# Three classes of slots: an own tile works on four of six slot tiles, and its third product reads stored, fetched rows

## The chip, the cores and the metric

The kernel runs on the 8 cores of one Trainium2 chip, each with the same program and its own part of the nodes. The metric is the device time of the slowest core in microseconds. Engines are named as in the profile: PE (TensorE), DVE (VectorE), ACT (ScalarE), POOL (GpSimd), SP (SyncE, which here only issues transfers).

## The reference, cut to what matters

Four layers on 2048 nodes of 512 values, each as a residual under a layernorm. `adj` is sparse and symmetric, with a full diagonal; each node has about four neighbours beside itself.

```python
def _act_quant(x, alpha, b):
    n = float(2 ** b - 1)
    return jnp.round(jnp.minimum(x / alpha, 1.0) * n) / n * alpha

def _L2_gnn_ref(input, adj, adj_scaling_factor, weight, wgt_alpha, act_alpha, act_alpha2):
    ...
    support = jax.nn.relu(jnp.matmul(x / act_delta, weight_q / wgt_delta) * act_delta * wgt_delta)
    support_q = _act_quant(support, act_alpha2, bit)
    output = jnp.matmul(adj / adj_scaling_factor, support_q / support_delta)
    return output * adj_scaling_factor * support_delta

def _L3_gnn_ref(sent_embed, adj_tensor, W_q, b_q, W_k, b_k, W_v, b_v):
    q, k, v = (sent_embed @ W.T + b for W, b in ...)
    spare_z = scale * (q @ k.T) * adj_tensor
    spare_z = jnp.where(spare_z == 0.0, -10000.0, spare_z)
    return jax.nn.relu(jax.nn.softmax(spare_z, axis=1) @ v)

x = _layernorm(x + _L0_gnn_ref(x, adj, adj))
x = _layernorm(x + _L1_gnn_ref(x, adj, ...))
x = _layernorm(x + _L2_gnn_ref(x, adj, ...))
x = _layernorm(x + _L3_gnn_ref(x, adj, ...))
```

`_L0_gnn_ref` multiplies x twice by (normalised) adjacency matrices. A layer's value at a node hangs on the node's neighbours alone: for a core's 256 own nodes, the last layer needs x3 (what the third layer gives) at these nodes and their neighbours only.

## The kernel before, in words

Nodes are cut into 16 tiles of 128 (T = 16). A core turns the order of the nodes so that its own are the first two tiles (OWN = 2). The work of `structured` (line 175) goes in stages:

1. *First and second product*: the adjacency as a pattern B of zeros and ones (fp16, in SBUF, all 16 x 16 tiles), times v1 and then v2, each a pair of a high and a low fp16 half. A tile of a product is 32 matmuls of 512 columns on PE (16 tiles x 2 halves; lines 1419 and 1438). In the second, the loop over m = 0 to 15 has on PE `product`, two steps behind it `turn_q` (transposes), and `support(m)` (line 1471: 4 matmuls of 512 columns), and on DVE `summed_up` (line 932), moments (924, 925), checks of the adjacency's rows (878) and the support's rounding, whose low half is `v3_low(m)`.
2. *The choice of slots*, within that loop from m = CHOICE_AT = 11 on: which of the other 1792 nodes are neighbours of own ones. PE counts them (`neighbours`), ranks them (`places`), DVE compares 14 columns of places with the slot numbers (`choice`, line 991, in two batches of 7), PE turns that into node numbers and scales d (`d_slots`, line 1499). A neighbour gets the next free of 6 x 128 slots: CT = 8 tiles, two own ones and six slot tiles.
3. *Third products* for the 8 tiles. For a slot tile POOL fetches rows of adjT by node number (`gather`, line 520, 1 MB) and of x2 (`x2_again`, line 529); DVE makes the pattern from them (`compared`, line 1042), PE transposes it in two halves (`turn_b`, line 1555), ACT copies that to SBUF (`turned`), and PE does 32 matmuls, line 1538 (`third`). DVE adds x2 (`x3_made`, line 1107), POOL makes the deviation (lines 542, 543), DVE normalises (1124), ACT makes the high half and DVE the low one (`x3_low`, 1128); PE transposes the pair (`turn_x`, line 1576). In between stand the weights of the attention (`weight_low`, line 1047), q and t, and the `verdict` (from line 1013 on): whether the adjacency is of the form that this path assumes. If it isn't, a flag sends all cores to `another_try` with more slots.
4. *Attention* of the own tiles over all 8 tiles: `scores` (1024 columns for each own tile and twelve passes), `masked` and `scored` (line 1177) on DVE, exponentials on ACT, `turn_p` and `weigh`, then the value weights and the last layernorm.

The order is written out by hand, engine by engine, in blocks like this; each step waits on semaphores for what it reads, and an engine does its steps strictly in the order of the program. The third products on PE:

```python
third(0, range(T - 4), "v3_low")        # own tiles first
...
for m in range(OWN, CT):
    third(m, range(0, 4))
    ...
    turn_b(m + 1, 0)
    third(m, range(8, 12))
    turn_x(m - 1)
    turn_b(m + 1, 1)
    third(m, range(12, 14))
    ...
```

PSUM has 8 banks; a third product writes to bank 0, 1 or 2 (`bank`, `bank_free`, lines 341 and 349) and needs it empty.

## Time and profile before

| | |
|---|---|
| median of 3 runs | 379.08 us (378.59 to 379.09) |
| the profiled execution | 378.8 us |
| its span on core 0, the slowest (all cores: 373.3 to 375.5) | 375.5 us |
| PE busy there | 361.6 us, 96% |
| DVE busy | 275.3 us, 73% |
| ACT busy | 169.4 us, 45% |
| POOL busy | 72.3 us, 19% |

The span is what the trace records of one core; the execution's own time is 3.3 us more. Busy time is the sum of an engine's instructions; a wait of an engine is put down to the line whose result came last. In the time-ordered rows of the trace, a row is a start (us from the span's start), a busy time, engine, line, operation, output and input, and a count where instructions follow each other; a bracket behind a row gives the idle time ahead of it and what ended it.

### The profile page before, as it was taken

How to read it: one execution, taken by the hardware profiler on the slowest of the kernel's cores; microseconds unless marked ns; L12 is line 12 of the kernel's file. 1: busy time of each engine (PE TensorE's matmuls, PEld its weight loads, DVE VectorE, ACT ScalarE, POOL GpSimd, SP SyncE). 2: the span in 40 equal slices, each digit the busy share in tenths (PEclk: the TensorE clock that was granted, in tenths of full speed). 3: DMA queues.
4: the chain of work that ended last, by engine and by line, in shares of the span. 5: the costliest groups of instructions: out<-in, count | busy, mean ns of one | idle time of the engine just before them, and what ended most of it. 6: DMA issues, size and time to landing. Idle time of an engine off the chain costs nothing.

```text
span 375.1 us, 5558 instructions; the slowest of 8 cores (373.3 to 375.5 us)
## 1 busy us (share of the span) xinstructions
PE 361.0 (96%) x2090; PEld 181.6 (48%) x2090; DVE 275.7 (73%) x558; ACT 169.1 (45%) x228; POOL 75.5 (20%) x139
## 2 busy tenths in 40 slices
PE   7699999999899999999999999999999999999994
PEld 6344444444344444444444454554445757555542
DVE  1578756569988758899887777896568867497684
ACT  3565566633231643656653353422435355352440
POOL 6223322220000013022311121102245323101001
PEclk9989999999999999999999999999999999999999
DMA  7999999990036485887556404023759841000001
GB/s 175 327 333 329 327 316 340 318 312 21 0 107 196 121 231 114 194 210 194 132 112 145 110 28 142 28 65 105 193 150 247 281 141 30 1 2 0 2 1 57
DMA packets 16349, 57.54 MB, mean 153 GB/s; under 512 B 2217, under 2 KB 3009, under 8 KB 13250
## 3 DMA queue, kind: packets, MB, share of 16 engines
q1 hardware_dynamic: 12530, 45.12, 42.5%
q0 software_dynamic: 1344, 7.87, 7.4%
q10 hardware_dynamic: 2448, 4.20, 2.9%
q8 instruction: 16, 0.26, 0.3%
q14 instruction: 11, 0.09, 0.1%
HBM read 52.45 MB, written 4.73 MB: 152 GB/s over the span
## 4 chain that ended last, share of the span: by engine, by line
PE 84%; DMA 5%; DVE 4%; issue 3%; POOL 2%; ACT 1%; SPq 0%; POOLq 0%; DVEq 0%; ACTq 0%
PE psum L1438 42%; PE psum L1419 13%; PE psum L1538 8%; PE psum L1396 4%; PE psum L1471 3%; DMA arena<-in_adj 3%; PE psum L1625 3%; DMA arena<-in_adjT,arena 2%; PE psum L1663 1%; PE psum L1588 1%; PE psum L1599 1%; PE psum L1677 1%; PE psum L1463 1%; PE psum L1555 1%; PE psum L1576 1%
## 5 line engine op out<-in xcount | busy, mean ns | idle before, releaser
L1438 PE MATMUL psum<-big 128*128 128x512 f16 x728 | 162.0, 379 | 0.0
L1438 PEld LDWEIGHTS psum<-big 128*128 128x128 f16 x728 | 70.4, 98 | 81.2
L1538 PE MATMUL psum<-big 128*128 128x512 f16 x256 | 58.7, 379 | 0.0
L1419 PE MATMUL psum<-big 128*128 128x512 f16 x210 | 49.3, 388 | 2.4 <-DVE big L791 2.4
L1538 PEld LDWEIGHTS psum<-big 128*128 128x128 f16 x256 | 24.3, 98 | 25.7
L1419 PEld LDWEIGHTS psum<-big 128*128 128x128 f16 x210 | 20.6, 99 | 29.1 <-DVE big L791 4.3
L495 POOL TENSOR_SCALAR small<-small 128x1 f32<-128x1 f32 x16 | 11.4, 713 | 115.1 <-DVE small L925 115.1
L612 ACT ACTIVATE arena<-psum,small 128x512 f32<-128x512 f32 x16 | 11.0, 687 | 49.4 <-PE psum L1471 49.4
L576 ACT ACTIVATE big<-arena,small 128x512 f16<-128x512 f32 x16 | 11.4, 719 | 36.1 <-DVE arena L811 28.3
L791 DVE SCALAR_TENSOR_TENSOR big<-arena,small,big 128x512 f16<-128x512 f32 x16 | 12.0, 752 | 19.6 <-ACT big L570 19.6
L583 ACT ACTIVATE arena<-arena,small 128x2048 f32<-128x2048 f32 (+15 forms) x16 | 19.1, 1192 | 10.0 <-DVE arena L878 10.0
L570 ACT ACTIVATE big<-arena,small 128x512 f16<-128x512 f32 x16 | 11.6, 722 | 24.4 <-POOL small L483 24.4
L932 DVE SCALAR_TENSOR_TENSOR arena<-psum,small,arena 128x512 f32<-128x512 f32 x16 | 12.0, 750 | 13.2 <-PE psum L1438 13.2
L564 ACT ACTIVATE big<-arena 128x2048 f32<-128x2048 f32 x11 | 20.9, 1901 | 1.2 <-DMA arena<-in_adj 1.2
L878 DVE SCALAR_TENSOR_TENSOR arena<-arena,small 128x2048 f32<-128x2048 f32 (+15 forms) x16 | 21.4, 1347 | 0.0
L542 POOL TENSOR_SCALAR small<-small 128x1 f32<-128x1 f32 x10 | 5.9, 587 | 73.1 <-DVE small L925 50.1
L585 ACT ACTIVATE arena<-arena,small 128x2048 f32<-128x2048 f32 (+15 forms) x16 | 19.3, 1204 | 0.5
L1396 PE MATMUL psum<-big 128*128 128x512 f16 x72 | 17.8, 379 | 0.0
L924 DVE BATCH_NORM_STATS2 small<-arena 128x6 f32<-128x512 f32 x24 | 16.7, 695 | 0.8
L1471 PE MATMUL psum<-arena,big 128*128 128x512 f16 x64 | 16.4, 379 | 0.0
L816 DVE SCALAR_TENSOR_TENSOR big<-arena,small,big 128x512 f16<-128x512 f32 x16 | 12.0, 748 | 5.8 <-ACT big L576 5.7
L668 ACT ACTIVATE arena<-arena 128x512 f16<-128x512 f32 x8 | 5.0, 631 | 24.8 <-DVE arena L1124 24.8
(266 smaller groups left out, 508.9 us busy)
## 6 DMA issues: line engine op xcount, KB each, us to landing
arena<-in_adj SPq DMA_DIRECT2D x12, 1024.0 KB, 12.7
arena<-in_x SPq DMA_DIRECT2D x16, 256.0 KB, 12.6
big<-in_adj SPq DMA_DIRECT2D x4, 1024.0 KB, 12.6
x_scratch<-arena ACTq DMA_DIRECT2D x16, 256.0 KB, 5.5
arena<-in_adj SPq DMA_DIRECT2D x3, 512.0 KB, 6.1
arena<-row_scratch SPq DMA_DIRECT2D x1, 1024.0 KB, 15.9
arena<-in_adjT SPq DMA_DIRECT2D x1, 1024.0 KB, 14.8
big<-in_L_w SPq DMA_DIRECT2D x1, 1024.0 KB, 17.7
```

Source lines behind the costliest of these rows:

```text
L564: act.activation(unread, stage[slot(k)], ACT.Copy, accum_out=row_sum[:, k:k + 1])\
L583: act.activation(part, part, ACT.Square, bias=mem.minus_half).then_inc(S("squared"), 1)
L585: act.activation(part, part, ACT.Square, bias=minus_quarter, accum_out=miss[:, i:i + 1])\
L791: dve.scalar_tensor_tensor(v1[:, k, 1, :], x[:, k, :], dz[:, k:k + 1], v1[:, k, 0, :], ALU.mult, ALU.subtract).then_inc(S("v1_low"), 1)
L816: dve.scalar_tensor_tensor(v2[:, i, 1, :], hbuf[i % 2], alpha[:, i:i + 1], v2[:, i, 0, :], ALU.mult, ALU.subtract).then_inc(S("v2_low"), 1)
L878: dve.scalar_tensor_tensor(plain_slot(i), plain_slot(i), r[:, i:i + 1], r_row[:, i * P:N], ALU.mult, ALU.mult, accum_out=rho_sum[:, i:i + ...
L924: chained(dve.bn_stats(stats, buf))
L1396: last = pe.matmul(psum[:, RESIDENT, :], B[:, k, i * P:(i + 1) * P], v1[:, k, h, :], start=(k == 0 and h == 0), stop=(k == till - 1 and h ...
L1419: last = pe.matmul(psum[:, j, :], B[:, k, j * P:(j + 1) * P], v1[:, k, h, :], start=(k == 0 and h == 0), stop=(k == T - 1 and h == 1), ski ...
L1438: last = pe.matmul(psum[:, bank(s), :], B[:, k, i * P:(i + 1) * P], v[:, k, h, :], start=(k == first and h == 0), stop=(k == T - 1 and h = ...
L1471: last = pe.matmul(psum[:, 6 + m % 2, :], qT[m % 2][:, k, :], wq8[:, k, :], start=(k == 0), stop=(k == K4 - 1))
L1538: last = pe.matmul(psum[:, bank(THIRD + t), :], b_turned(t, k), v3[:, k, h, :], start=(k == 0 and h == 0), stop=(k == T - 1 and h == 1), s ...
```

## The change

It adds a function `structured_split`, a reworked copy of `structured`, which is run first. The old function stays as what `another_try` calls, with other sizes (9 tiles). In the new one:

- *Classes*. The six slot tiles (2 to 7) hold neighbours in three classes: only of own tile 0, of both (the shared ones, from slot 256 or behind the first class to 512), only of own tile 1. So own tile 0 works on the tiles 0 to 5, own tile 1 on 0, 1 and 4 to 7 (`LOCAL`). The scores, masks, exponentials and weighing go over six tiles for each, in UNITS of 4 tiles and then 2. `neighbours` counts apart for each own tile (28 tiny matmuls), `nearness` and `placed` on DVE make the classes, and `placed_right` also checks the shared class's end.
- *Own third products*. The third product of an own tile contracts over its 2 own tiles (4 matmuls, line 1667) and its 4 slot tiles (8 matmuls, line 1673), where 16 tiles took 32. For this the rounded rows v3 are stored tile by tile by SP into `v3_scratch` (`v3_store`, line 454), and POOL fetches the six slot tiles' rows (`v3_again`, line 570, 256 KB each) once all 16 are stored; the pattern of slots against own nodes is fetched from a second input with the adjacency's first 256 columns (line 558) and compared on DVE (`own_compared`).
- *Order*. Third products go in the order 2, 3, 4, 0, 1, 5, 6, 7 (ORDER; an x3 step's number n is its place there). The choice stands at m = 9 rather than 11. The slot tiles 2 and 3 are turned during the second product, both halves through PSUM bank 3; pattern copies have three buffers rather than two. Weights come as W_q, W_k, W_v through one buffer. The verdict stands on DVE behind `t_out`, where it stood behind x3_low(2). The last scores of own tile 1 are done in two halves of 128 columns.

The diff's core (`structured` against `structured_split`, left out where only names, places in SBUF or the spelling of loops change):

```diff
+    LOCAL = ((0, 1, 2, 3, 4, 5), (0, 1, 4, 5, 6, 7))
+    ORDER = (2, 3, 4, 0, 1, 5, 6, 7)
+    UNITS = ((0, 0), (1, 0), (0, 1), (1, 1))
+    CHOICE_AT = 9
...
# SP
+            for m in range(12):
+                v3_store(m)
...
+            for m in range(13, T):
+                v3_store(m)
...
# POOL
+                if m == NODES_AT + 1:
+                    for t in range(OWN, CT):
+                        pool.indirect_dma_start(own_raw[:, t - OWN, :], None, a["adjT_own"],
...
+            x2_again(2)
+            x2_again(3)
+            gather(5)
+            x2_again(4)
+            pool.wait_ge(S("v3_stored"), 16 * T)
+            pool.wait_ge(S("p2_done"), T)
+            v3_again(2)
+            v3_again(3)
+            deviation(0)
+            v3_again(4)
+            deviation(1)
+            v3_again(5)
+            v3_again(6)
+            v3_again(7)
+            gather(6)
+            deviation(2)
...
# ACT
+            turned(2, 1)
             qT_out(T - 2)
+            turned(3, 0)
+            turned(3, 1)
             support(T - 2)
...
# DVE, second product
+                if m == CHOICE_AT + 2:
+                    placed_right()
+                if m == NODES_AT + 1:
                     d_row_out()
+                    compared(2)
+                if m == NODES_AT + 2:
+                    compared(3)
+            own_compared()
             support(T - 2)
             v3_low(T - 2)
-            compared(OWN)
-            weight_low(1, 0)
-            weight_low(1, 1)
             support(T - 1)
             v3_low(T - 1)
# DVE, third products
+            compared(4)
+            weight_low(0, 0)
+            weight_low(0, 1)
+            x3_summed(0)
...
+            bias_pair()
+            weight_low(1, 0)
+            weight_low(1, 1)
+            x3_summed(2)
...
+            t_out()
+            verdict()
+            masked(0)
+            masked(2)
+            masked(3)
+            scored(0)
+            masked(1)
+            x3_summed(7)
+            p_low(0)
+            x3_made(7)
+            scored(1)
+            x3_low(7)
...
# PE
+            def third_own(i):
+                n = POS[i]
+                name, value = bank_free(THIRD + n)
+                pe.wait_ge(S(name), value)
+                for k in range(OWN):
+                    for h in range(2):
+                        pe.matmul(psum[:, bank(THIRD + n), :], B[:, k, i * P:(i + 1) * P], v3[:, k, h, :],
...
+                pe.wait_ge(S("own_b"), CT - OWN)
+                pe.wait_ge(S("slots_in"), 2 * 16 * (CT - OWN))
+                for t in LOCAL[i][OWN:]:
+                    for h in range(2):
+                        last = pe.matmul(psum[:, bank(THIRD + n), :], own_b[:, t - OWN, i * P:(i + 1) * P],
+                                         v3_slots[:, t - OWN, h, :], start=False, stop=(t == LOCAL[i][-1] and h == 1),
...
+            third(4, range(0, 12))
+            turn_x(0)
+            third(4, range(12, 16))
+            turn_b(5, 0)
+            third_own(0)
+            turn_x(1)
+            turn_b(5, 1)
+            third_own(1)
+            third(5, range(0, 4))
+            turn_x(2)
+            third(5, range(4, 8))
+            turn_b(6, 0)
...
+            scores(0)
+            third(7, range(14, 16))
+            scores(1)
+            scores(2)
+            turn_x(7)
+            scores(LAST, 0)
```

Three places of the order show what moves. In these listings a row is a line, an operation, output and input, the shape, a count, and the semaphores that the engine waits for ahead of it (their names end in the step that sets them: `b_turned` is ACT's copy of a turned pattern, `x3_low` DVE's low half). The first place is PE where the slot tiles' products follow each other, before (from the first slot tile's product on, behind both own ones; line 1538 is `third`, 1555 `turn_b`, 1576 `turn_x`):

```order
L1538 MATMUL psum<-big 128x512 [waits slots8_b_turned]
L1538 MATMUL psum<-big 128x512 x7
L1576 MATMUL psum<-ident,arena 128x128 [waits slots8_x3_low]
L1576 MATMUL psum<-ident,arena 128x128 x7
L1555 MATMUL psum<-ident,arena 128x128 [waits slots8_b_turned,slots8_b_slots]
L1555 MATMUL psum<-ident,arena 128x128 x7
L1538 MATMUL psum<-big 128x512 x8
L1555 MATMUL psum<-ident,arena 128x128 [waits slots8_b_turned,slots8_b_slots]
L1555 MATMUL psum<-ident,arena 128x128 x7
L1538 MATMUL psum<-big 128x512 [waits slots8_b_turned,slots8_h3_made]
L1538 MATMUL psum<-big 128x512 x7
L1576 MATMUL psum<-ident,arena 128x128 [waits slots8_xT_made,slots8_x3_low]
```

And now, from `turn_x(0)` on (line 1654 is `third`, 1619 `turn_b`, 1701 `turn_x`, 1667 and 1673 `third_own`):

```order
L1701 MATMUL psum<-ident,arena 128x128 [waits split_x3_low]
L1701 MATMUL psum<-ident,arena 128x128 x7
L1654 MATMUL psum<-big 128x512 [waits split_b_turned]
L1654 MATMUL psum<-big 128x512 x7
L1619 MATMUL psum<-ident,arena 128x128 [waits split_b_turned,split_b_slots]
L1619 MATMUL psum<-ident,arena 128x128 x7
L1667 MATMUL psum<-big 128x512 [waits split_h3_made]
L1667 MATMUL psum<-big 128x512 x3
L1673 MATMUL psum<-big,arena 128x512 [waits split_slots_in,split_own_b]
L1673 MATMUL psum<-big,arena 128x512 x7
L1701 MATMUL psum<-ident,arena 128x128 [waits split_xT_made,split_x3_low]
L1701 MATMUL psum<-ident,arena 128x128 x7
```

The own products, which took 64 matmuls ahead of this stretch, now stand in it with 12 matmuls each (the second follows behind these rows), and wait for the fetched rows (`slots_in`); turn_x(0) stands in the third product of the sequence, as before, but that one is now a slot tile's.

The second place is POOL from the gather of a slot tile's rows on, before (line 520 is `gather`, 529 `x2_again`, 542 and 543 the deviation):

```order
L520 DMA arena<-in_adjT,arena 128x2048 [waits slots8_h_made,slots8_node_of,slots8_rstd]
L520 DMA arena<-in_adjT,arena 128x2048 [waits slots8_b_slots]
L529 DMA arena<-x_scratch,arena 128x512 [waits slots8_x2_stored1,slots8_x2_stored0]
L542 TENSOR_SCALAR small<-small 128x1 [waits slots8_aggr]
L543 TENSOR_TENSOR small<-small 128x1 [waits slots8_pool_chain]
L520 DMA big<-in_adjT,arena 128x2048 [waits slots8_p3_done,slots8_rstd]
L529 DMA arena<-x_scratch,arena 128x512
L542 TENSOR_SCALAR small<-small 128x1 [waits slots8_aggr]
L543 TENSOR_TENSOR small<-small 128x1 [waits slots8_pool_chain]
```

And now (line 526 is `gather`, 564 `x2_again`, 570 `v3_again`, 577 and 578 the deviation):

```order
L526 DMA arena<-in_adjT,arena 128x2048 [waits split_b_slots]
L564 DMA arena<-x_scratch,arena 128x512
L570 DMA big<-v_scratch,arena 128x1024 [waits split_p2_done,split_v3_stored]
L570 DMA big<-v_scratch,arena 128x1024
L577 TENSOR_SCALAR small<-small 128x1 [waits split_aggr]
L578 TENSOR_TENSOR small<-small 128x1 [waits split_pool_chain]
L570 DMA big<-v_scratch,arena 128x1024 [waits split_rstd]
L577 TENSOR_SCALAR small<-small 128x1 [waits split_aggr]
L578 TENSOR_TENSOR small<-small 128x1 [waits split_pool_chain]
L570 DMA big<-v_scratch,arena 128x1024 [waits split_rstd]
L570 DMA big<-v_scratch,arena 128x1024 x2
L526 DMA arena<-in_adjT,arena 128x2048 [waits split_b_slots]
```

Six fetches of v3 rows are new. Two of them stand ahead of the first deviation of x3, one between the first and the second, three between the second and the third (which follows behind these rows).

The third place is DVE around the first x3 tiles, before (1107 is the sum, 1124 the normalising, 1128 the low half, 1042 `compared`, 1095 the rows of own nodes):

```order
L1107 SCALAR_TENSOR_TENSOR arena<-psum,small,arena 128x512 [waits slots8_x2_in2,slots8_x3_low,slots8_p3_done]
L924 BN_STATS small<-arena 128x6 [waits slots8_h3_made]
L925 BN_AGGR small<-small 128x2 [waits slots8_dve_chain]
L1042 TENSOR_SCALAR big<-big 128x2048 [waits slots8_bT_psum,slots8_gathered1]
L1124 TENSOR_SCALAR arena<-arena,small 128x512 [waits slots8_rstd]
L1128 TENSOR_TENSOR arena<-arena 128x512 [waits slots8_x3_high]
L1095 SCALAR_TENSOR_TENSOR arena<-big,small,arena 128x128 [waits slots8_b_turned]
L1095 SCALAR_TENSOR_TENSOR arena<-big,small,arena 128x128
```

And now (1195 the sum, 1202 the normalising, 1207 the low half, 1128 `compared`, 1183 rows, 1242 the biases, 1133 `weight_low`):

```order
L1128 TENSOR_SCALAR arena<-arena 128x2048 [waits split_bT_psum,split_gathered1]
L1183 SCALAR_TENSOR_TENSOR arena<-big,small,arena 128x128 x4
L1242 CAST small<-small 128x4 [waits split_biases_in]
L1243 TENSOR_TENSOR small<-small 128x4 [waits split_dve_chain]
L1133 SCALAR_TENSOR_TENSOR big<-big 128x1024 [waits split_w3_high] x2
L1195 SCALAR_TENSOR_TENSOR arena<-psum,small,arena 128x512 [waits split_x2_in4,split_x3_low,split_p3_done]
L988 BN_STATS small<-arena 128x6 [waits split_h3_made]
L989 BN_AGGR small<-small 128x2 [waits split_dve_chain]
L1183 SCALAR_TENSOR_TENSOR arena<-big,small,arena 128x128 [waits split_b_turned]
L1183 SCALAR_TENSOR_TENSOR arena<-big,small,arena 128x128
L1202 TENSOR_SCALAR arena<-arena,small 128x512 [waits split_rstd]
L1195 SCALAR_TENSOR_TENSOR arena<-psum,small,arena 128x512 [waits split_x3_low,split_p3_done]
```

The sums are now steps of their own, apart from the normalising; ahead of the third one stand the biases and both halves of `weight_low(1)`, which before stood ahead of the last tile's support.

## Rows read from the trace of the kernel before

**Rows 1.** The page's span and busy times, TensorE's waits (us, times, longest).

```profile
span 375.5 us, 5558 instructions; the slowest of 8 cores (373.3 to 375.5 us)
...
PE 361.6 (96%) x2090; PEld 181.2 (48%) x2090; DVE 275.3 (73%) x558; ACT 169.4 (45%) x228; POOL 72.3 (19%) x139
...
PE psum L1576 <- DVE arena L1128: 1.2, 2, 0.8
```

**Rows 2.** TensorE in order of time (start, us, line, operation, count).

```profile
250.24 1.19 PE L1499 MATMUL psum<-arena 128*128 128x4 f16 x42
...
266.20 5.34 PE L1538 MATMUL psum<-big 128*128 128x512 f16 x24
...
271.38 1.03 PE L1471 MATMUL psum<-arena,big 128*128 128x512 f16 x4
...
283.18 0.61 PE L1555 MATMUL psum<-ident,arena 128*128 128x128 f16 x8
...
283.63 1.89 PE L1538 MATMUL psum<-big 128*128 128x512 f16 x8
```

**Rows 3.** VectorE in order of time, second product, m = 9 to 13.

```profile
214.69 0.08 DVE L878 DVE_READ_ACCUMULATOR arena<-arena,small 128x1 f32 x1
...
215.88 0.75 DVE L932 SCALAR_TENSOR_TENSOR arena<-psum,small,arena 128x512 f32<-128x512 f32 x1 [1.10 <-PE psum L1438]
...
222.12 0.08 DVE L878 DVE_READ_ACCUMULATOR arena<-arena,small 128x1 f32 x1
...
228.89 0.55 DVE L961 CAST arena<-arena 128x768 f16<-128x768 int32 x1
...
230.78 0.17 DVE L973 TENSOR_SCALAR arena<-psum 128x14 f32<-128x14 f32 x1
...
245.93 2.39 DVE L991 TENSOR_SCALAR arena<-arena 128x768 f16<-128x768 f16 x7
```

**Rows 4.** DMA issues with us to landing, then GpSimd in order of time.

```profile
x_scratch<-arena ACTq DMA_DIRECT2D x1, 256.0 KB, 4.3
...
out_x<-big SPq DMA_DIRECT2D x2, 256.0 KB, 2.0
...
arena<-x_scratch,arena POOLq DMA_INDIRECT x1, 3.7
...
299.32 1.12 POOL L542 TENSOR_SCALAR small<-small 128x1 f32<-128x1 f32 x1 [5.97 <-DVE small L925]
...
302.92 0.97 POOL L529 DMA_INDIRECT arena<-x_scratch,arena  x1 [0.31 <-issue]
```

**Rows 5.** ScalarE, then VectorE: the steps on weights of 128x1024, two each.

```profile
268.92 1.99 ACT L621 ACTIVATE arena<-arena 128x1024 f16<-128x1024 f32 x2
...
270.46 2.35 DVE L1047 SCALAR_TENSOR_TENSOR arena<-arena 128x1024 f16<-128x1024 f32 x2
```

**Rows 6.** VectorE in order of time, third products and after.

```profile
293.45 0.17 DVE L1013 TENSOR_SCALAR small<-small 128x16 f32<-128x16 f32 x1
...
297.32 0.17 DVE L1033 TENSOR_REDUCE small<-small 128x1 f32<-128x16 f32 x1
...
332.26 0.75 DVE L1177 SCALAR_TENSOR_TENSOR arena<-psum,small,arena 128x512 f32<-128x512 f32 x1
...
336.41 0.75 DVE L1107 SCALAR_TENSOR_TENSOR arena<-psum,small,arena 128x512 f32<-128x512 f32 x1
...
339.18 0.55 DVE L1124 TENSOR_SCALAR arena<-arena,small 128x512 f32<-128x512 f32 x1 [1.07 <-POOL small L543]
...
340.42 0.69 DVE L1128 TENSOR_TENSOR arena<-arena 128x512 f16<-128x512 f32 x1 [0.69 <-ACT arena L668]
```

**Rows 7.** TensorE on core 2 early on, its granted clock there; core 0.

```profile
18.89 4.71 PE L1419 MATMUL psum<-big 128*128 128x512 f16 x14 [2.42 <-DVE big L791]
...
20.00:21.00 1.00, 1.00 (x4) 0.31 (x3) 1.00 (x3) 0.00 (x0) 0.79 (x2) 0.50 0.98 301
...
18.98 3.18 PE L1419 MATMUL psum<-big 128*128 128x512 f16 x14 [2.19 <-DVE big L791]
```

More of the change, by code:

```diff
@@ L48 @@
 ROUNDS = 2
[L50 removed]
+WIDER = (9, 3)
 WARM_UP = (40, 14, 17)
@@ L3005, in gnn_stack @@
             mem.clear_sems()
-            structured(nc, mem, a, x2_dram, rows_dram, out, flag, out_stored, *TRIED[1])
+            structured(nc, mem, a, x2_dram, rows_dram, out, flag, out_stored, *WIDER)
             nc.sync.wait_ge(out_stored, 2 * 16 * OWN)
```

1411 lines of the change are left out of this document (1408 added, 3 removed).

## The prediction

> **What bounds the kernel now.** I read the page first, then TensorE's waits, then its order in time from the second product on, and last the engines that feed it. On the page TensorE (PE) is busy 96% of the span, VectorE (DVE) 73% [rows 1]. The waits view shows the other side: from the third products on PE waited 1.2 us for the low parts of x3 [rows 1] and for nothing else of weight. So every microsecond of matmul that is taken out comes back as time, as long as the new order does not make PE wait. That order is the question here.
>
> **Prices.** A 512-column matmul costs 215.8 ns: 24 of them run from 266.20 to the next row at 271.38 [rows 2]. Eight 128-column transposes hold PE for 0.45 (283.18 to 283.63), 0.056 each [rows 2]. The tiny matmuls of the choice cost 0.028 (42 in 1.19) [rows 2]. A 128x1024 step of ScalarE (ACT) is 1.0, one of DVE 1.18 [rows 5]. A chained small DVE operation follows the last by 0.215 (18 steps from 293.45 to 297.32) [rows 6].
>
> **Work taken out.** Third products go from 8 x 32 matmuls to 6 x 32 + 2 x 12: 40 fewer, 8.6 us. Scores go from 1024 to 768 columns for each of two own tiles and twelve passes: the worth of 12 matmuls, 2.6. Weighing goes from 48 to 36 matmuls: 2.6. Transposes of the numerators go from 32 to 24: 0.45. Added are 14 tiny matmuls for the ranks and 15 for the slots: 0.8. Net **13.5 us less work** on PE. All of it lies on the chain. The exponentials and masks that shrink too lie on engines that were not the bound.
>
> **Waits put in, second product.** The choice now stands at m = 9 and 10, where DVE still checks rows. At m = 9 it ended at 214.77 and went on at 215.88, when the next product was done [rows 3]. Now the parts of d (228.89 to 230.78, 1.9) and six small operations (1.3) come on top: it ends at 217.9. PE's next product ends at 215.7, later by 0.75 for the neighbours' matmuls, and after four matmuls more (0.85) PE reaches the ranks at 217.3: it waits 0.6. At m = 10 DVE needs its usual 6.3 (215.88 to 222.2), eight small operations (1.7) and seven comparisons of full width (2.3) [rows 3]: 10.3, where PE needs 8.8 to its next step: 1.5. Bank 3 alone takes the turned rows of slot tiles 2 and 3, and turned(2,1) stands on ACT behind v3_high(13), which hangs on support(13): PE arrives 2.4 after that support and can go on after 3.6, 1.2 late. Last, turn_b(4,0) needs compared(4), which stands on DVE behind v3_low(15): relu 0.7, round 0.9, high 0.7, low 0.75, compare 1.2 and hops make 4.3, covered by 8 matmuls (1.7): 2.6. Together **6.0** (4.5 to 7).
>
> **Waits put in, the fetched rows.** Let V be the end of v3_low(15). Only then is the last v3 tile stored. The nearest stores are x2's (4.3 under a gather) and the output's (2.0 alone) [rows 4]; I take 4.3 to 5.5 because a 1 MB gather runs beside it here as well, and 2.0 is the low end. POOL then issues two fetches at 0.97 + 0.31 each [rows 4], and only behind them the deviation of the first x3 tile: about 1.0, as the wait of 1.07 shows [rows 6], to 1.8 where its first step alone took 1.12 [rows 4]; DVE normalises it (0.5) and sums the next tile (1.6), a second deviation follows, and then fetches 5, 6 and 7. The last lands 3.7 us after its issue, as the lone x2 fetch did [rows 4]. The sum is this: 5.1 to the landed store, 2.8 for two fetches, 1.3 for the deviation, 2.2 on DVE, 1.4 for the second deviation, 2.9 to the last issue and 4.0 to its landing make V + 19.7 (18 to 22). PE's own work from V to that point is the compare (1.25), two turn_b, 8 matmuls, 24 matmuls, turn_x, 8 matmuls, turn_b, 4 matmuls: V + 12.5. So PE loses **7.2** (5.5 to 9.6), first at turn_x(0), which hangs on the same deviation, then at third_own(0). By the Trainium skill, page DMA: Bandwidth & Descriptors, section Anatomy of one DMA, a fetch of 256 KB would take an estimated 2.6 us (a fixed 2.0 plus the bytes). By that price the wait would be 1.1 shorter; the row of 3.7 is what I use.
>
> **Waits put in, third products.** third(5) needs the bank of third(4), freed by x3_summed(2); that stands on DVE behind weight_low(1), behind weight_high(1) on ACT, behind turned(5,1), whose transposes come after third_own(0). From the end of third_own(0): 0.5 to the first copy, copy 1.0, turned 1.0, two weight halves 2.0, one low half 1.2, sum 0.75 [rows 5, 6] and hops, 6.7; PE has 3.5 of work: 3.2. Then turn_x(2) needs x3_low(2), behind the deviation and x3_summed(3): 5.5 from the start of x3_summed(2) against 0.75 + 1.7 of PE: 3.0. Then turn_b(6,0) needs compared(6), behind x3_made(3), x3_summed(4), x3_low(3): 4.4 against 2.2: 2.2. Together **8.4** (7 to 10).
>
> **Waits put in, the end.** The verdict, 19 small operations (4.1) [rows 6], now stands on DVE between t_out and the first scores. From t_out's end: verdict, three masks 1.0, scored(0) 1.7 (from 332.26, with its largest value and bias), a mask 0.45, x3_summed(7) 1.7 (from 336.41 to the wait before 339.18), p_low 0.65, x3_made 0.5, scored(1) 1.7, x3_low(7) 0.6 [rows 6]: 12.4, and 0.4 of hops. PE covers 7.4 with scores(0) to (2) and 4 matmuls: **5.4** (4 to 6.5). The transposes after it wait for DVE once more, some **2.0** (1 to 3).
>
> **The sum.** 6.0 + 7.2 + 8.4 + 5.4 + 2.0 = 29.0 us of new waits, less 1.2 of old ones [rows 1], less 13.5 of work: +14.3. The profiled execution took 378.8 (its core 0 spanned 375.5 [rows 1]); the median of the runs is 379.08, 0.3 above it. 378.8 + 14.3 = **393 us**. With all low ends (22) it is 386, with all high ends (36) 400.
>
> **Rivals.** (1) *The clock falls in the waits.* On core 2 PE was idle 2.42 us early on and its next 14 matmuls took 4.71 us, with the granted clock at 0.50, the lower of its two levels (1.2 GHz); on core 0 the same 14 came after an idle of 2.19 and took 3.18 [rows 7]. So 1.5 us were lost, and not on every core. Most of the new waits are as long; where a second wait follows at once the loss is swallowed, so some four count: 393 + 6 = 399. The Trainium skill, page TensorE: Matmul & The Clock Gate, section HAM oscillation, says that waits between bursts of matmuls set the clock back so that each burst starts slow; by that rule it is this case, and the row of core 2 agrees with it.
> (2) *The fetched rows come in time*: stores land like the output's in 2.0 and POOL is quicker than its rows. Then the 7.2 is gone: 386.
> (3) *The other side: the feeding engines run ahead.* The place is DVE from v3_low(15) on. If V comes some 7 us earlier against PE than I make it, the fetch chain is covered and the lead carries through the third products and the end: 7.2 + 8.4 + 5.4 are gone, 393 - 21 = 372. It decides in favour of faster once these three shrink from 21 to under 7. For it speaks that DVE is busy only 73% and has less to do after the choice; against it that each of these waits follows from the program's order on DVE, ACT and POOL, not from their load.
> (4) *The classes do not fit and the second pass runs.* That would nearly double the time. Counted from the reference's adjacency, the eight cores hold 669 to 723 nodes for 768 places, and the shared class ends at 361 to 413 of 512: practically excluded.
>
> **How the numbers follow.** A change under 0.2% can't be told from none here. Forecast 0.66, clock 0.12, rows in time 0.10, ahead 0.10, second pass under 0.01; the rest is a sum that happens to come out even, 0.02. The first three are slower: 0.88. The likeliest time is 393. The low and high ends of the sum give 386 to 400, rivals 1 and 2 lie at 399 and 386, and I set 384 to 402.
>
> **What would show it.** TensorE's waits view should name DVE's lines of x3_low, compared and x3_summed and a DMA of v_scratch at third_own, with some 29 us in all, and its busy time should be 13 us lower. Wrong would be: third_own(0) without a wait, turn_x(7) reached after x3_low(7), or a busy share that stays at 96%. If the granted clock is at its lower level after the waits, rival 1 holds.

## The result, and the profile after

The changed kernel takes 408.09 us (median of 10 runs, 406.20 to 409.62), the kernel before beside it 378.63 (378.32 to 379.62). The ratio is 1.0768, 95% interval 1.0743 to 1.0792: slower by 29 us, where 393 (384 to 402) was forecast. The direction was right and the size was not.

The profiled execution took 407.6 us. Its page, of the slowest core (3):

```profile
span 405.9 us, 5519 instructions; the slowest of 8 cores (395.9 to 405.9 us)
...
PE 364.5 (90%) x2047; PEld 181.0 (45%) x2047; DVE 277.1 (68%) x566; ACT 169.2 (42%) x228; POOL 87.3 (22%) x152
```

PE has 43 instructions fewer than before and is busy 2.9 us *longer* [rows 1]. Something makes the same instructions slow. The waits view of PE on that core (total, times, longest) shows the other part:

```profile
PE psum L1701 <- DVE arena L1207: 8.2, 3, 5.4
PE psum L1619 <- DVE arena L1128: 6.4, 3, 2.7
PE psum L1673 <- DMA big<-v_scratch,arena: 4.2, 1, 4.2
PE psum L1654 <- DVE arena L1195: 3.0, 1, 3.0
PE psum L1870 <- ACT big L804: 2.4, 1, 2.4
...
PE psum L1595 <- DVE arena L1072: 1.1, 1, 1.1
PE psum L1619 <- ACT arena L694: 1.1, 1, 1.1
```

The first four are the ones that the prediction named: x3_low (1207), compared (1128), the fetched rows (v_scratch at third_own, 1673), x3_summed (1195). With four small ones (0.8, 0.6, 0.5, 0.4), which are left out above, the new waits add up to 28.7 us. Now PE in order of time on core 3:

```profile
226.88 1.20 PE L1595 MATMUL psum<-big,arena 128*128 128x4 f16 x42 [1.06 <-DVE arena L1072]
227.94 5.30 PE L1529 MATMUL psum<-big 128*128 128x512 f16 x16
...
298.61 1.03 PE L1667 MATMUL psum<-big 128*128 128x512 f16 x4
303.86 3.55 PE L1673 MATMUL psum<-big,arena 128*128 128x512 f16 x8 [4.22 <-DMA big<-v_scratch,arena]
...
309.00 1.89 PE L1673 MATMUL psum<-big,arena 128*128 128x512 f16 x8
313.88 3.44 PE L1654 MATMUL psum<-big,arena 128*128 128x512 f16 x8 [3.00 <-DVE arena L1195]
318.56 0.62 PE L1701 MATMUL psum<-ident,arena 128*128 128x128 f16 x8 [1.24 <-DVE arena L1207]
319.02 1.89 PE L1654 MATMUL psum<-big,arena 128*128 128x512 f16 x8
...
369.67 1.03 PE L1701 MATMUL psum<-ident,arena 128*128 128x128 f16 x8 [5.43 <-DVE arena L1207]
...
390.43 3.59 PE L1884 MATMUL psum<-big 128*128 128x512 f16 x8
```

Read the rows of eight 512-column matmuls against each other. third_own(1) at 309.00 takes 1.89; third_own(0) at 303.86, which comes out of a wait of 4.22, takes 3.55, and third(5) at 313.88, out of a wait of 3.00, takes 3.44. Behind the wait of 1.24 eight take 1.89 again. The windows of two of these stretches (columns: length, PE busy and its instructions, granted clock, DMA share, GB/s) say why:

```profile
303.80:307.20 3.40, 3.34 (x8) 0.50 0.57 236
313.80:317.40 3.60, 3.44 (x8) 0.54 0.77 251
```

The granted clock is at the lower of its two levels, 1.2 rather than 2.4 GHz. Seven such stretches lie on core 3: at 227.9, 283.2, 303.9, 313.9, 323.7, 369.7 and 390.4. Six of them come out of waits of 2.3 to 5.4 us, or of two with a few matmuls between (2.40 and 0.53). The first comes behind a wait of only 1.06 and the 42 tiny matmuls of the choice; on the other seven cores the sixteen matmuls behind the same wait take the usual 3.61. Eight matmuls from 303.86 to the next row take 3.36 where 1.73 is the usual; five others lose 1.6 to 1.7 each in the same way and the long one from 369.7 on loses 4.1. Together that is **14 us**. This is rival 1, which the prediction put at 6 us and gave 0.12. The clock fell on every core, but not equally often (span and mean granted clock; the mean was 0.993 to 1.000 before):

```profile
core 1: 395.9 us, clock 0.973
...
core 3: 405.9 us, clock 0.954
```

Core 1 has 26.3 us of new waits, 2.4 less than core 3; most of the 10 us between their spans is that it lost less to the slow clock. Its third_own(0) comes out of a wait of 3.05 at full speed:

```profile
300.72 1.89 PE L1673 MATMUL psum<-big,arena 128*128 128x512 f16 x8 [3.05 <-DMA big<-v_scratch,arena]
```

Last the chain of the fetched rows. v3_low(15) starts at 281.21 on DVE and takes 0.75, so V, its end, is 281.96. GpSimd in order of time on core 3:

```profile
288.34 0.96 POOL L570 DMA_INDIRECT big<-v_scratch,arena  x1 [7.55 <-DMA v_scratch<-big]
...
298.49 0.96 POOL L570 DMA_INDIRECT big<-v_scratch,arena  x1 [0.27 <-issue]
```

The store was in at V + 6.4 (5.1 had been taken), the last fetch was issued at 298.5 behind two deviations and the DVE steps that feed them, and PE went on at 303.86 = V + 21.9 (forecast V + 19.7, 18 to 22). On the other cores PE went on between V + 19.4 and V + 24.2. From the last issue to PE it took 5.4 us on core 3 and 3.7 to 7.1 over the cores, under other transfers. The Trainium skill, page DMA: Bandwidth & Descriptors, section Anatomy of one DMA, gives an estimate of 2.6 us for a fetch of this size; the measurement decides.

### The profile page after: what moved, and what is told of

The parts are those of the page before. It is cut to its first block, busy times and chain, and to the rows that moved or that the text cites. A ratio compares the mean times of both kernels' runs of the same rounds, so it can differ in the third digit from the quotient of the medians.

```text
span 405.9 us, 5519 instructions; the slowest of 8 cores (395.9 to 405.9 us)
## 1 busy us (share of the span) xinstructions
PE 364.5 (90%) x2047; PEld 181.0 (45%) x2047; DVE 277.1 (68%) x566; ACT 169.2 (42%) x228; POOL 87.3 (22%) x152
## 4 chain that ended last, share of the span: by engine, by line
PE 66%; DVE 15%; DMA 8%; POOL 3%; issue 3%; ACT 3%; SPq 0%; DVEq 0%; POOLq 0%; ACTq 0%
PE psum L1529 35%; PE psum L1510 9%; DMA arena<-in_adj 6%; PE psum L1654 5%; PE psum L1487 3%; PE psum L1562 3%; PE psum L1802 2%; DVE small L988 2%; DMA v_scratch<-big 2%; PE psum L1713 1%; DMA big<-v_scratch,arena 1%; PE psum L1884 1%; POOL big L570 1%; DVE arena L1195 1%; POOL small L578 1%
## 5 line engine op out<-in xcount | busy, mean ns | idle before, releaser
L1529 PE MATMUL psum<-big 128*128 128x512 f16 x728 | 163.7, 382 | 0.0
L1529 PEld LDWEIGHTS psum<-big 128*128 128x128 f16 x728 | 70.7, 99 | 82.7 <-issue 2.5
L1510 PE MATMUL psum<-big 128*128 128x512 f16 x210 | 47.9, 379 | 2.7 <-DVE big L855 2.6
L1510 PEld LDWEIGHTS psum<-big 128*128 128x128 f16 x210 | 19.8, 98 | 29.4 <-DVE big L855 6.9
L1654 PE MATMUL psum<-big 128*128 128x512 f16 x128 | 30.2, 383 | 0.0
L855 DVE SCALAR_TENSOR_TENSOR big<-arena,small,big 128x512 f16<-128x512 f32 x16 | 12.0, 751 | 22.0 <-ACT big L632 22.0
L645 ACT ACTIVATE arena<-arena,small 128x2048 f32<-128x2048 f32 (+15 forms) x16 | 19.1, 1191 | 11.2 <-DVE arena L942 11.2
L996 DVE SCALAR_TENSOR_TENSOR arena<-psum,small,arena 128x512 f32<-128x512 f32 x16 | 12.0, 750 | 14.9 <-PE psum L1529 13.5
L1654 PE MATMUL psum<-big,arena 128*128 128x512 f16 x64 | 19.1, 443 | 3.0 <-DVE arena L1195 3.0
L1654 PEld LDWEIGHTS psum<-big 128*128 128x128 f16 x128 | 12.3, 99 | 13.7 <-issue 0.8
L1487 PE MATMUL psum<-big 128*128 128x512 f16 x72 | 17.8, 379 | 0.0
```

The lines of the kernel that those rows point to most:

```text
L645: act.activation(part, part, ACT.Square, bias=mem.minus_half).then_inc(S("squared"), 1)
L855: dve.scalar_tensor_tensor(v1[:, k, 1, :], x[:, k, :], dz[:, k:k + 1], v1[:, k, 0, :], ALU.mult, ALU.subtract).then_inc(S("v1_low"), 1)
L1487: last = pe.matmul(psum[:, RESIDENT, :], B[:, k, i * P:(i + 1) * P], v1[:, k, h, :], start=(k == 0 and h == 0), stop=(k == till - 1 and h ...
L1510: last = pe.matmul(psum[:, j, :], B[:, k, j * P:(j + 1) * P], v1[:, k, h, :], start=(k == 0 and h == 0), stop=(k == T - 1 and h == 1), ski ...
L1529: last = pe.matmul(psum[:, bank(s), :], B[:, k, i * P:(i + 1) * P], v[:, k, h, :], start=(k == first and h == 0), stop=(k == T - 1 and h = ...
L1654: last = pe.matmul(psum[:, bank(THIRD + n), :], b_turned(t, k), v3[:, k, h, :], start=(k == 0 and h == 0), stop=(k == T - 1 and h == 1), s ...
```

## The experiments

Theory A from here on: the time before, less the matmuls taken out, plus the waits that the order of the program makes, plus a fall of the clock behind the longer ones. All ratios are to the kernel before, beside it on the same chip.

| run | what differs | us (median) | ratio, 95% interval |
|---|---|---|---|
| the change | | 408.09 | 1.0768 (1.0743 to 1.0792) |
| e1_warm | PE kept busy in the waits | 399.12 | 1.0545 (1.0513 to 1.0577) |
| e2_gaps | kernel before, six waits of 3.0 to 5.7 | 421.22, one run | |
| e3_verdict | verdict earlier | 404.42 | 1.0698 (1.0665 to 1.0730) |
| e4_patterns | two comparisons moved | 407.95 | 1.0791 (1.0753 to 1.0829) |
| e5_order | another order | 386.86 | 1.0243 (1.0225 to 1.0260) |
| e6_gaps_short | kernel before, six waits of 0.2 to 1.6 | 382.31, one run | |
| e7_order2 | e5 and several moves | 381.01 | 1.0075 (1.0047 to 1.0104) |
| e8_order3 | e7, W_q after the fetched rows, other moves | 381.68 | 1.0100 (1.0082 to 1.0119) |
| e9_order4 | e8, W_q, a gather and others moved | 377.00 | 0.9972 (0.9943 to 1.0002) |
| e10_fetches | e9, fetches one behind the other | 377.18 | 0.9977 (0.9962 to 0.9993) |
| e11_fetches_wq | e10, W_q later | 386.38 | 1.0222 (1.0197 to 1.0248) |
| e12_gather | e10, gather behind the fetches | 379.09 | 1.0036 (1.0015 to 1.0057) |

**e1_warm: is it the clock?** Matmuls that nobody reads were put ahead of nine waits, so that PE has work there (4 to 22 each, 92 in all):

```diff
+            def keep(count, b, moving):
+                for _ in range(count):
+                    pe.matmul(psum[:, b, :], ident[:], moving, start=True, stop=True, skip_group_check=True)
...
+                if i == 0:
+                    keep(16, 4, v3[:, 0, 0, :])
                 pe.wait_ge(S("own_b"), CT - OWN)
                 pe.wait_ge(S("slots_in"), 2 * 16 * (CT - OWN))
...
+            keep(22, 6, x3[:, 0, 0, :])
             turn_x(7)
```

> The changed kernel, with matmuls of 512 columns that nobody reads put ahead of eight of TensorE's waits, about as many as fit into each (10, 5, 5, 16, 12, 4 and 8 in the third products, 22 ahead of the last turn_x, 10 ahead of the first turned attention). Theory A, the granted clock: the waits stay as long as they were (some 28 us in all), but TensorE isn't idle in them, so the seven stretches at the lower clock on core 3 (about 14 us lost) shrink to the one behind the choice's comparisons, which has no such matmuls; the time falls from 408 to 395 to 399. Theory B, transfers: the matmuls are slow because transfers of 236 to 296 GB/s run beside three of the stretches; then the slow stretches stay where they are and the time is 408 or a little more. Theory C: only the waits cost time and the longer matmuls are an artefact of modelled ends: 408.

Measured: 399.12, a little over 9 us less than the change with 20 us more of matmuls. That is the slow end of what theory A expected. Every core's mean clock is 0.994 to 0.996. PE in order of time on the slowest core (2), at third_own(0) and third(5):

```profile
298.46 3.62 PE L1683 MATMUL psum<-big,ident 128*128 128x512 f16 x16
304.56 1.89 PE L1675 MATMUL psum<-big,arena 128*128 128x512 f16 x8 [2.49 <-DMA big<-v_scratch,arena]
...
309.77 2.75 PE L1683 MATMUL psum<-big,ident 128*128 128x512 f16 x12
312.93 1.90 PE L1654 MATMUL psum<-big,arena 128*128 128x512 f16 x8 [0.41 <-DVE arena L1195]
```

At third(5) PE stands for 3.0 us as before (12 unread matmuls and 0.41), and then runs at full speed; on the same core of the change these eight matmuls took 2.83 behind an empty wait of 3.00. At third_own(0) core 2 had been at full speed in the change too. On core 3 it hadn't: there the eight take 1.89 here, behind 16 unread matmuls and a wait of 0.56 for the same transfer, and 3.55 in the change, behind an empty 4.22. So the slow stretches are not the trace's own (C), nor slow operands or transfers (B): keeping PE busy takes them away. It gives back 9 us, not 14: where PE runs faster, it arrives earlier at the next wait, whose end is set by other engines. Waits and unread matmuls together came to 32.9 us on core 2, against 28.7 of waits in the change.

**e2_gaps and e6_gaps_short: what does a wait alone cost?** The kernel before, with a wait of PE in the second product at m = 2 to 7, ended by a chain of small GpSimd steps; nothing else changes:

```diff
+                if m in GAPS:
+                    pool.wait_ge(S("p2_done"), m + 1)
+                    for _ in range(GAPS[m]):
+                        chained(pool.memset(gap_col, 0.0))
+                    pool.memset(gap_col, 0.0).then_inc(S("gap"), 1)
...
+                if m - 1 in GAPS:
+                    pe.wait_ge(S("gap"), m - 2)
```

> The kernel before, with six waits of TensorE put into the second product, ahead of the tiles 3 to 8, each ended by a chain of 2, 4, 6, 8, 11 and 15 small steps on GpSimd (an estimated 0.5 to 4 us). Nothing else is changed, and nothing else makes TensorE wait there. Theory A: up to about 1 us of idle time the next 16 matmuls take 3.45 us as ever; from some length on they take about 1.65 more, whatever the length, on every core. Rival: the loss grows with the wait, or there is none in the second product, because the slow matmuls of the changed kernel have to do with the fetched rows.

> The kernel before with six waits of TensorE put into the second product again, now shorter (an estimated 0.7, 2.3, 1.2, 2.5, 1.5 and 3 us ahead of the tiles 3 to 8), since the first try gave only waits of 3.0 to 5.7 us, which lost 0 to 3.1 us each. Theory A: waits up to about 1.2 us lose nothing, those from 2.3 on lose about 1.6 on most cores. Rival: already the short ones lose 1.6, so that it is the number of waits that counts.

The waits came out longer than meant in the first (2.97 to 5.65 us), as the chain stood behind GpSimd's own steps. The first wait on cores 0 and 4, PE in order of time:

```profile
155.87 5.32 PE L1446 MATMUL psum<-big 128*128 128x512 f16 x16 [2.97 <-POOL small L505]
```

```profile
154.91 3.63 PE L1446 MATMUL psum<-big 128*128 128x512 f16 x16 [2.98 <-POOL small L505]
```

Behind this wait of 2.97, six of seven cores took 4.9 to 5.3 for sixteen matmuls, and core 4 took the usual 3.63 (on core 1 the first wait was 4.81 long). All 41 longer waits (4.3 to 5.7) cost 1.3 to 2.9 us more. So the loss was neither the same whatever the length nor there on every core, as theory A had it. In the second run the waits again missed the lengths that were meant (0.7 to 3): they were 0.20, 0.97, 0.51, 1.29, 0.66 and 1.60 long; the longest, on core 1:

```profile
198.20 3.63 PE L1446 MATMUL psum<-big 128*128 128x512 f16 x16 [1.60 <-POOL small L500]
```

All 48 stretches took 3.63: no loss at any core. A wait of up to 1.6 us cost its own length, and one of 3 us on most cores half as much again. The Trainium skill, page TensorE: Matmul & The Clock Gate, section HAM oscillation, says that waits between bursts of matmuls set the clock back; the trace agrees for the waits of 3 us and more, and shows no loss behind those up to 1.6. Between 1.6 and 3 neither run has a wait; in the change waits of that length went either way (2.61 at third_own(0) of core 2 at full speed, 2.65 at turn_b(4,0) of core 3 slow).

**e3_verdict.** The 19 small steps of the verdict go back ahead of the support of m = 14, out of the way of the last scores:

```diff
             own_compared()
+            verdict()
             support(T - 2)
...
             t_out()
-            verdict()
```

> The changed kernel with the verdict's 19 small steps moved on VectorE from behind t_out to behind own_compared, where it has 3.6 us of idle time. Theory A: the wait of 5.4 us at the last turn_x shrinks by 4.1 to some 1.3, which is too short for the clock to fall, so the 4 us that were lost behind it come back as well: 8 us faster than the changed kernel, about 400. Waits alone (theory C): 4.1 faster, 404. Rival: another step on VectorE or ScalarE holds the last turn_x anyway, no change.

Measured: 404.42, 3.7 us less. The wait of turn_x(7) on core 3 went from 5.43 to 3.21, and not to 1.3. DVE now came to the first scores before PE had made them and waited for PE itself, 1.89 (its row below), so of the verdict's 4.1 only 2.2 reached turn_x(7). A wait of 3.21 still let the clock fall, on all eight cores:

```profile
354.41 0.75 DVE L1258 SCALAR_TENSOR_TENSOR arena<-psum,small,arena 128x512 f32<-128x512 f32 x1 [1.89 <-PE psum L1764]
...
362.28 0.62 PE L1701 MATMUL psum<-ident,arena 128*128 128x128 f16 x8 [3.21 <-DVE arena L1208]
362.74 1.40 PE L1764 MATMUL psum<-big,arena 128*128 128x128 f16 x12
```

So the size that theory A gave (8) was missed by half: the wait shrank by half of what was expected, and not far enough for the clock to stay. The total is the 404 of theory C, but this run doesn't show its reason, since the wait itself gave only 2.2.

**e4_patterns.** `compared(4)` was put ahead of the last support, so that turn_b(4,0) finds it, and `compared(5)` behind the first rows:

```diff
+            compared(4)
             support(T - 1)
             v3_low(T - 1)
...
-            compared(4)
...
             own_rows(2)
+            compared(5)
```

> The changed kernel with two comparisons of slot tiles earlier on VectorE: the one of tile 4 ahead of the last support, in idle time, and the one of tile 5 behind the first sum of x3. The waits of 2.65 and 1.5 us at turn_b go. Theory A (the chain of stored and fetched rows sets when third_own may run, and nothing on it moves): the wait at third_own grows by what the others lose, to 8 to 10 us; the time changes by -2 (one fall of the clock less) to 0. Rival: each wait is a cost of its own, and the time falls by 4.1, or by 6 with the clock.

Measured: 407.95, no change. The waits of turn_b(4,0) and turn_b(5,0) are gone and stand elsewhere (waits view of its slowest core):

```profile
PE psum L1701 <- DVE arena L1208: 14.5, 3, 7.9
...
PE psum L1673 <- DMA big<-v_scratch,arena: 2.2, 1, 2.2
```

The 7.9 stand at turn_x(0), behind the first deviation, and 2.2 at third_own(0): together what theory A expected at third_own(0) alone (8 to 10). Here the chain from the last v3 tile through store, fetches and deviations sets the end, though PE came to it earlier.

**e5_order to e8_order3: more work ahead of the fetched rows.** The third products go 2, 3, 4, 5, 0, 1, 6, 7, so that 32 more matmuls stand ahead of third_own(0); the first deviation goes ahead of the fetches; patterns and verdict come early:

```diff
-    ORDER = (2, 3, 4, 0, 1, 5, 6, 7)
+    ORDER = (2, 3, 4, 5, 0, 1, 6, 7)
...
+            deviation(0)
             pool.wait_ge(S("v3_stored"), 16 * T)
...
             v3_again(3)
-            deviation(0)
```

> The changed kernel with the same work in another order: slot tile 5 ahead of the own tiles (ORDER 2, 3, 4, 5, 0, 1, 6, 7), so that 32 matmuls more lie between the storing of v3 and third_own; the first deviation of x3 ahead of the v3 fetches on GpSimd; the patterns of tiles 4, 5 and 6 compared earlier; the verdict behind own_compared; W_k's low parts behind bias_pair in VectorE's spare time; masks and the last x3 ahead of the scores. Theory A: the 28 us of waits were put there by the order and not by the work, and the clock falls only behind long waits; with waits of about 5 us left and no fall behind them, the 13.5 us less of work show: 405.9 - 23 - 10 = about 372 us, faster than the kernel before. Rival: the engines that feed TensorE (VectorE above all) are the bound in this stretch, or the fetches stay late at third_own (4 us or more), and the time stays at 380 to 390.

Measured: 386.86, 21 us less than the change, but not 372: the rival's 380 to 390 held. third_own(0) still waited 2.1 to 6.5 us by core. The next two, among other moves, moved what stood beside the fetches and at the end: in e7, W_k's load behind the fetched rows, the chain of the scales ahead of the last copies, and the slot numbers' matmuls into the next product; in e8, W_q's load behind the fetched rows too.

> The kernel of the run before (the new order), with the waits that were left in it taken up: the load of W_k waits until the fetched rows are in (it ran beside them, and the transfers were at 0.97 of their share), its steps on ScalarE and VectorE come later; the last x2 tile is stored ahead of the turned patterns of tile 3; turn_x(5) stands ahead of the last 8 matmuls of third(6), and its copy ahead of the weights' high parts; the 6 small steps of the scales stand ahead of the last two copies of the numerators; the slots' small matmuls stand 8 matmuls later, in the next product. Theory A: third_own's wait of 2 to 6.5 us, q_own's of 2.6, the attended's of 2.4 and the choice's of 1.1 shrink to under 1 each, and with them go four falls of the clock of about 1.5 each: 386.9 - 16 = some 370 us, faster than the kernel before by 2%. Rival: the fetched rows still come late, since storing, fetching and the deviations follow each other on one queue whatever else runs: 378 to 382.

> The order of the run before, where the transfers were at 0.94 to 1.03 of their share while the gathers of tiles 4 and 5, W_q and the v3 stores ran together, so that the comparison of tile 5 held VectorE and v3_low(15), and the fetched rows came 2.3 to 6.1 us late. Now W_q is loaded only when the fetched rows are in, its steps come later, the comparison of tile 5 stands behind v3_low(15), q's steps ahead of x3's seventh tile on VectorE, and the last copy of xT ahead of the second exponential. Theory A: third_own's wait shrinks to under 2 us on every core and the clock no longer falls behind it; the waits of 2.1 (turned(4)), 1.6 (t_own) and 1.2 (the last scores) go: 381 - 10 = 368 to 373 us, faster than the kernel before by 2%. Rival: the chain of store, fetches and deviations is late by itself, 376 to 380, no better than the kernel before.

Measured: 381.01 and 381.68. In e7 the waits for the slot numbers and (most of) the one for the last transposes went, as expected. third_own(0) waited on, 1.0 to 6.1 in e7 and 3.5 to 9.7 in e8, where t_own also waited for the low part of q (1.6 to 4.4). Both totals missed what theory A expected; e7 lies where its rival had it (378 to 382), e8 above both sides.

**e9_order4, e10_fetches, e12_gather: what holds the fetches?** In e9 the gather of tile 6, a megabyte, goes behind four of the fetches and W_q's load starts with them (turn_b(6) on PE and the weights' steps move too). In e10 GpSimd issues the six fetches one behind the other; in e12 the gather stands right behind them (and W_k's halves move). From e9 to e10, with the loop over the fetches written out:

```diff
             v3_again(2)
             v3_again(3)
-            deviation(1)
             v3_again(4)
             v3_again(5)
-            gather(6)
-            deviation(2)
             v3_again(6)
             v3_again(7)
+            deviation(1)
+            deviation(2)
+            gather(6)
```

> The order of the run before. There v3_low(15) ended at 277.8 on core 1, but GpSimd could issue the first fetch at 287.4 only, since the last store of v3 ran beside the gathers of tiles 4 to 6 with the transfers at 0.95 to 1.00 of their share; while it waited, the second deviation stood behind the fetches, and W_q, loaded behind the fetches, took 12 us and held q. Now the gather of tile 6 stands behind four of the fetches, and W_q is loaded as soon as v3 is stored. Theory A: the store lands within 3 to 5 us of v3_low(15), third_own's wait (3.5 to 9 us) shrinks to under 2 on every core and t_own's (1.6 to 4.4) goes: 381.7 - 14 = 366 to 370 us, faster than the kernel before by 2 to 3%. Rival: the store's landing is slow by itself (6 us and more), and the time stays above 376.

> The fourth order (377.0 us) with GpSimd's six fetches of stored rows one behind the other; the second and third deviation and the gather of slot tile 6, which stood between them, come behind. If the order of GpSimd sets when the rows are in (theory A), the last fetch is issued some 4 us earlier (289 to 290 us of the span, from 293), third_own(0) waits 1.5 to 3 us rather than 3.9 to 5.9, the clock does not fall behind it, and the time is 371 to 374. If the transfers beside them set it (rival: the load of W_q at 282 and the gathers), the rows come in as late as before, near 300, and the time is 376 to 378.

> The order of e10_fetches with the gather of slot tile 6 right behind the six fetches on GpSimd, ahead of the second and third deviation, and with W_k's halves on ScalarE and VectorE behind the fifth and sixth x3 tile. If the waits of the new kernel are set by the order of GpSimd's issues alone (theory A), the gather is issued at 291 us rather than 295.8, turn_b(6,0), which waited 1.1 to 2.6 us there, and turn_x(4), which waited 1.6, wait under 0.5, third_own(0) still doesn't wait, no clock fall follows, and the time is 372 to 375, 1 to 2% below the kernel before. If the gather beside the fetches holds them up (rival: transfers), third_own(0) waits 2 us or more again and the time stays at 376 to 378.

Measured: 377.00, 377.18 and 379.09. GpSimd's first and last fetch and PE at third_own(0), on core 3 of e9:

```profile
282.86 1.08 POOL L571 DMA_INDIRECT big<-v_scratch,arena  x1 [1.12 <-issue]
...
292.77 0.95 POOL L571 DMA_INDIRECT big<-v_scratch,arena  x1 [0.27 <-issue]
```

```profile
301.43 3.57 PE L1674 MATMUL psum<-big,arena 128*128 128x512 f16 x8 [5.90 <-DMA big<-v_scratch,arena]
```

and of e10:

```profile
283.77 1.08 POOL L571 DMA_INDIRECT big<-v_scratch,arena  x1 [0.84 <-POOL small L579]
...
290.09 0.94 POOL L571 DMA_INDIRECT big<-v_scratch,arena  x1 [0.27 <-issue]
```

```profile
296.56 1.89 PE L1670 MATMUL psum<-big,arena 128*128 128x512 f16 x8
...
304.51 1.07 PE L1615 MATMUL psum<-ident,arena 128*128 128x128 f16 x16 [2.60 <-DVE arena L1124]
307.14 1.04 PE L1698 MATMUL psum<-ident,arena 128*128 128x128 f16 x8 [1.57 <-DVE arena L1205]
307.97 7.61 PE L1651 MATMUL psum<-big 128*128 128x512 f16 x24
```

In e9 third_own(0) waited 3.9 to 5.9 by core, where under 2 was expected. In e10 the span of issues shrank from 9.9 to 6.3 us, and third_own(0) found its rows without any wait on every core: on core 3 it began 18.6 us behind the first fetch in e9 and 12.8 in e10. GpSimd's order set that wait, as theory A has it, and not by the issues alone: from the last issue to PE it took 8.7 on that core in e9, where the gather of tile 6 had been issued ahead of the last two fetches, and at most 6.5 in e10. The time stayed, in the range of the rival (376 to 378) but not for its reason, because the gather now comes late: turn_b(6,0) waits 2.60 for the pattern from it, turn_x(4) 1.57 behind, and the clock falls (24 matmuls in 7.6, where 5.2 is usual). The wait has moved and not gone, which neither side had foreseen. In e12, with the gather issued at 289.5 to 291.0 by core, turn_b(6,0) waits 0.8 to 1.1 and third_own(0) at most 0.7, so behind the fetches the gather hardly holds them up, and the 2 us or more of the rival about transfers did not come. What transfers beside the fetches cost ahead of them isn't separated by these runs. But the expected 372 to 375 was missed: turn_x(4) still waits 1.57, W_k's low halves stood ahead of `compared(7)` on DVE, and PE waited for that pattern (the row is from core 3):

```profile
317.39 0.62 PE L1615 MATMUL psum<-ident,arena 128*128 128x128 f16 x8 [2.92 <-DVE arena L1124]
```

**e11_fetches_wq**: W_q's load only once the rows are in, its halves and W_k's later.

```diff
-            sp.wait_ge(S("v3_stored"), 16 * T)
+            sp.wait_ge(S("slots_in"), 2 * 16 * (CT - OWN))
             sp.dma_start(raw3, a["W_qT"]
```

> The same, and W_q is loaded only once the fetched rows are in, its halves on ScalarE and VectorE standing two x3 tiles later and W_k's later too. If GpSimd's order alone sets it (theory A), the time is that of the run beside it, 371 to 374, or up to 2 us more, if W_k now comes late for t_own. If the load of W_q delays the fetches (rival), third_own(0) waits 2 us less here than in the run beside it.

Measured: 386.38, and both sides missed. The fetched rows were in time, as in e10, so this run can't tell whether W_q's load delays them. turn_b(6,0) waited 5.4 for its pattern on core 3 (2.6 in e10), and t_own for the low part of q, which stands on DVE behind W_k's low halves, now late:

```profile
335.70 7.82 PE L1722 MATMUL psum<-big 128*128 128x256 f16 x48 [6.64 <-DVE big L1209]
```

e10 is the only one whose interval lies below the kernel before, by 0.2%; e9 is as good within its interval. In e12 the waits of PE that are new against the kernel before still add up to 11.8 us on core 2, as much as the work that was saved there (11.2, below). Whether an order without any wait over 2 us exists is open.

## Why the prediction missed, step by step

- **Work taken out**, 13.5 us. On core 2 of e12 (mean clock 0.992) PE is busy 349.8 us, on core 2 of the kernel before (0.993) 361.0: 11.2 less. That still holds 1.3 of a slow stretch (48 matmuls of 256 columns in 6.7 rather than 5.4), and the busy sum adds some 0.16 for each place where a run of matmuls is broken, of which there are more now. About right, at most 1 to 2 too high. That PE's busy time would show 13 less *in the changed kernel* was wrong: it showed 2.9 more, through the clock.
- **The waits.** In the changed kernel they are 28.7 in all, against 29.0. That agreement is partly chance: where PE runs slow it arrives late, and waits less. e1_warm shows them at full clock, each as the wait that is left plus the unread matmuls ahead of it (0.216 each), on core 2:

| term | forecast | the change, core 3 | full clock, e1_warm |
|---|---|---|---|
| second product | 6.0 | 0.44 + 1.06 + 1.06 + 2.65 = 5.2 | 5.3 |
| fetched rows | 7.2 | 1.53 + 1.49 + 4.22 = 7.2 | 1.9 + 1.5 + 5.9 = 9.3 |
| third products | 8.4 | 3.00 + 1.24 + 2.29 = 6.5 | 3.0 + 2.8 + 2.3 = 8.1 |
| last scores | 5.4 | 5.43 + 0.6 = 6.0 | 6.0 |
| transposes after | 2.0 | 0.82 + 2.40 + 0.53 = 3.8 | 4.1 |

  The right column adds up to 33. So two terms were sized too low, the fetched rows by 2.1 (the store alone took 1.3 longer than assumed in the change) and the transposes at the end by 2.1; the others are within 0.7. The places were all as named; among the third products turn_x(2) was given 3.0 and waited 1.24 (2.8 at full clock).
- **The clock**: this step failed. The likeliest case took the clock as full behind every wait, and rival 1, in which it falls, had a chance of 0.12 and the price "some four count: 393 + 6 = 399". Measured: seven falls on the slowest core, 14 us by the rows; e1_warm shows that this is the clock and that 9 us of it are net. PE's busy time says the same: 364.5 against 349.8 with the clock nearly full, 15 us. Two things in rival 1 were wrong. [rows 7] had shown the loss on one core and not on another behind nearly the same wait, and "not on every core" was taken as a discount. But the metric is the slowest of eight cores, each with many waits: the clock fell on all eight, to a mean of 0.954 on the slowest. And "where a second wait follows at once the loss is swallowed" held only in part: of 14 us of loss, 5 were swallowed.
- **What the miss of 15 us is made of**: 9 of clock, some 4 of longer waits at full clock, and 1 to 2 of less work saved. With the clock full, the change would be where e1_warm is, 399, inside the range; the clock alone carried it out.
- **Rival 2** (rows in time) did not occur; the chain was 2 us longer than forecast on the slowest core. **Rival 3** (372) did not occur: the three waits that it wanted below 7 came to 19.7 (7.2, 6.5 and 6.0). e5 to e12 looked for that lead by other orders; the best of them came to 377. **Rival 4** did not occur.

So the gain in work is real, but in this order some 33 us of waits and a net 9 of slow clock stand against it.

## What to carry to other kernels

Where PE was the bound at 96% and an edit breaks its work up, add up the new waits as before, and then ask of each whether it is long enough for the clock to fall: here up to 1.6 us, alone between full work, never was and 3 us mostly was, and each fall cost 1.3 us or more on top. Shorter waits were followed by a fall where another wait or many tiny matmuls stood beside them (1.57 behind 2.60 in e10; 1.06 ahead of 42 tiny ones, on one core of eight). Price that for the slowest core, not for the typical one. A wait that ends with another engine's chain isn't removed by work put ahead of it or by moving one step: shorten the chain itself, and look at what the step that made room is late for.

## What the runs showed of the hardware

- The fall of the clock varies between cores under one and the same wait: 2.97 us cost 1.3 to 1.7 us on six cores and nothing on one. The wait of 1.06 ahead of the choice's tiny matmuls was followed by a slow stretch on one core of eight, in the change (core 3) and in e1_warm (core 6).
- Forty-eight waits of 0.2 to 1.6 us, alone between stretches of full work, cost nothing beyond themselves. A wait of 1.57 behind another of 2.60 was followed by a slow stretch (e10).
- Unread matmuls in the waits, 20 us of them, made the kernel 9 us faster.
- A store of 256 KB, beside gathers and a fetch of other rows, was in 6.4 us behind the end of the step that made it, against 2.0 for the output's alone [rows 4]. Store and fetch back of rows chosen by number, with two deviations between, took 19.4 to 24.2 us by core.
